# State-space scan, attention and a mixture of experts in one kernel: alpha scaled later, wqkv split earlier, the experts' 64-row products made for two items at a time

### Which function is being tuned?

```python
x = x + _L0_conv_ref(_gn(x), ...)     # x: (4, 192, 32, 32); selective scan in 4 directions, layer norm, gelu
t = _to_tokens(x)                     # (4, 1024, 192)
t = t + _L1_attn_ref(_ln_t(t), Wqkv, Wproj, bproj, alpha)
t = t + _L1_ffn_ref(_ln_t(t), gate_w, gate_b, w1, b1, w2, b2)
x = _from_tokens(t, x)

# attention, 6 heads of 32
a = relu(q @ k.T * scale)
a = a / (sum(a, -1) + 1e-5)
attn = alpha * a + (1.0 - alpha) * (q @ k.T * scale) / N
out = (attn @ v) @ Wproj.T + bproj

# experts, 4 of them, the gates keep the top 2; all four are computed for all tokens
h = gelu(einsum('bsd,edh->ebsh', x, w1) + b1)      # 192 -> 768
y = einsum('ebsh,ehd->ebsd', h, w2) + b2           # 768 -> 192
out = einsum('bse,ebsd->bsd', masked, y)
```

### What does the change do?

Three edits. In the norm phase the two splits go ahead of `invert(1)` in both norms, and no longer behind `gelu(1)`. In attention VectorE scales alpha's columns, and waits for the loads of alpha and of the projection weights, behind its first jobs. In the experts' phase the pB matmuls of an even item are left until the odd item after it, and then those of both items are made in a row behind the odd item's pA. No product is added or taken away.

```diff
--- before.py
+++ after.py
@@ -949,9 +949,9 @@
             else:
                 invert(0)
                 squares(1)
+            split(0)
+            split(1)
             if ffn is not None:
-                split(0)
-                split(1)
                 act.wait_ge(norm_done, 1)
                 for i, (_, n) in enumerate(CT):
                     nc.scalar.activation(ffn["xh"][i][0:n, 0:L].bitcast(F32R), image(i, 0), ACT.Copy).then_inc(x_high, 1)
@@ -960,7 +960,7 @@
                 gelu(0)
                 gelu(1)
                 nc.scalar.preload_act_table_set("natural_log_exp_and_others")
-            for n in range(0 if ffn is None else 2, len(splits)):
+            for n in range(2, len(splits)):
                 split(n)
             if x1 is not None:
                 copy_mean(2)
@@ -1398,12 +1398,7 @@
             for i in range(2):
                 nc.vector.memset(kvd[i][:], 0.0).then_inc(set_done, 1)
             nc.vector.memset(qf[1][CT[1][1]:, :], 0.0).then_inc(set_done, 1)
-            dve.wait_ge(al_in, 3 * DMA)
-            for i in range(2):
-                nc.vector.tensor_scalar(lin_c[i][:], lin_c[i][:], -1.0 / L, 1.0 / L, ALU.mult, ALU.add).then_inc(linc_done, 1)
-            dve.wait_ge(linc_done, 2)
             dve.wait_ge(set_done, 3)
-            dve.wait_ge(w_in, 4 * DMA)
 
             def job(b, kind):
                 number = NUMBER[(b, kind)]
@@ -1513,6 +1508,11 @@
 
             for b, kind in FIRST:
                 job(b, kind)
+            dve.wait_ge(al_in, 3 * DMA)
+            for i in range(2):
+                nc.vector.tensor_scalar(lin_c[i][:], lin_c[i][:], -1.0 / L, 1.0 / L, ALU.mult, ALU.add).then_inc(linc_done, 1)
+            dve.wait_ge(linc_done, 2)
+            dve.wait_ge(w_in, 4 * DMA)
             for g in range(B * STEPS + 1):
                 if g < B * STEPS:
                     relu(2 * g)
@@ -1694,10 +1694,13 @@
                 for half in range(2):
                     nc.tensor.matmul(pA[e % 2][:, half * HALF:(half + 1) * HALF], w2[:, e, t, 0:128],
                                      hid[n % 3][:, half * HALF:(half + 1) * HALF], start=(t == 0), stop=(t == HT - 1))
-                for half in range(2):
-                    last = nc.tensor.matmul(pB[e % 2][half * BLK:(half + 1) * BLK, :], w2[:, e, t, 128:C],
-                                            hid[n % 3][:, half * HALF:(half + 1) * HALF], start=(t == 0), stop=(t == HT - 1))
-                last.then_inc(y_full, 1)
+                if n % 2:
+                    for m in (n - 1, n):
+                        e, t = divmod(m, HT)
+                        for half in range(2):
+                            last = nc.tensor.matmul(pB[e % 2][half * BLK:(half + 1) * BLK, :], w2[:, e, t, 128:C],
+                                                    hid[m % 3][:, half * HALF:(half + 1) * HALF], start=(t == 0), stop=(t == HT - 1))
+                        last.then_inc(y_full, 1)
 
             def body(b, first):
                 if not first:
```

### What did one profiled run look like?

One profiled execution on the slowest core, in us unless ns is written; L12 is line 12 of the kernel. 1 busy time (PEld: TensorE's weight loads), 2 busy tenths in 40 slices (PEclk: granted clock), 3 DMA queues, 4 the chain that ended last, 5 costly groups with the idle time before them and its releaser, 6 DMA issues. The chain is left out here.

```text
span 2525.0 us, 26930 instructions
## 1 busy us (share of the span) xinstructions
PE 2267.2 (90%) x9570; PEld 994.0 (39%) x9570; DVE 1678.8 (66%) x1275; ACT 1058.8 (42%) x1196; POOL 1286.5 (51%) x552
## 2 busy tenths in 40 slices
PE   7988889977899888998776689999998999999998
PEld 3433233322333223332222145454542555555554
DVE  4699999999998999989999744545545211011111
ACT  3445454544654445555443545444543311111111
POOL 0689999899998999989998200000002200000000
PEclk9998999999999989999899889999997999999999
DMA  3121111122111112211111331333223102010100
GB/s 89 45 49 42 34 43 36 42 51 59 42 34 44 34 42 51 59 42 34 42 34 34 114 77 39 84 75 92 60 66 105 52 13 59 17 50 25 50 25 12
DMA packets 43618, 126.06 MB, mean 50 GB/s; under 512 B 11288, under 2 KB 12248, under 8 KB 43352
## 3 DMA queue, kind: packets, MB, share of 16 engines
q1 hardware_dynamic: 43480, 124.32, 19.9%
HBM read 32.99 MB, written 9.50 MB: 17 GB/s over the span
## 5 line engine op out<-in xcount | busy, mean ns | idle before, releaser
L704 POOL TENSOR_TENSOR hc<-hst,bc 128x1024 f32<-128x1024 f32 x384 | 907.9, 2384 | 112.6 <-DVE hst L641 110.9
L641 DVE TENSOR_TENSOR_SCAN hst<-pda,dbu 128x1024 f32<-128x1024 f32 x384 | 874.3, 2277 | 7.1 <-DVE dbu L632 5.9
L495 ACT ACTIVATE pda<-pda,a_neg 128x1024 f32<-128x1024 f32 x384 | 416.1, 1086 | 434.3 <-PE pda L328 431.1
L632 DVE TENSOR_TENSOR dbu<-pdtu,bc 128x1024 f32<-128x1024 f32 x384 | 461.0, 1201 | 55.0 <-PE pdtu L315 54.5
L328 PE MATMUL pda<-pdt,sel 128*128 128x512 f32 x768 | 295.3, 467 | 106.7 <-DVE hst L641 105.7
L315 PE MATMUL pdtu<-pdu,sel 128*128 128x512 f32 x768 | 312.7, 489 | 59.3 <-DVE dbu L632 56.2
L356 PE MATMUL py<-hc,ssum 128*32 128x256 f32 x3072 | 350.2, 528 | 16.5 <-POOL hc L704 16.0
L1838 DVE SCALAR_TENSOR_TENSOR work<-pA,b,gA 128x1024 f32<-128x1024 f32 x16 | 20.5, 1284 | 459.3 <-PE pB L1698 452.4
L1742 ACT ACTIVATE hid<-ph,b 128x1024 f32<-128x1024 f32 x96 | 106.9, 1113 | 434.2 <-PE ph L1682 434.2
L328 PEld LDWEIGHTS pda<-pdt,sel 128*128 128x128 f32 x768 | 121.4, 199 | 366.7 <-DVE hst L641 265.7
L302 PE MATMUL pz<-xy,wbc 128*128 (+1 forms) x480 | 222.0, 549 | 7.8 <-ACT spR L455 2.6
(11 more groups left out here) (241 smaller groups left out, 2440.5 us busy)
## 6 DMA issues: line engine op xcount, KB each, us to landing
pdt<-tH SPq DMA_DIRECT2D x48, 256.0 KB, 3.6
pdt<-tL SPq DMA_DIRECT2D x48, 256.0 KB, 4.3
pdu<-spW SPq DMA_DIRECT2D x48, 256.0 KB, 4.3
pdu<-spL SPq DMA_DIRECT2D x48, 256.0 KB, 4.5
stack<-hi SPq DMA_DIRECT2D x64, 128.0 KB, 2.4
stack<-lo SPq DMA_DIRECT2D x64, 128.0 KB, 2.4
gA<-gates_scratch SPq DMA_DIRECT2D x16, 512.0 KB, 4.2
udup<-xy SPq DMA_DIRECT2D x24, 256.0 KB, 4.7
```

Source lines behind the costliest of these rows:

```text
L495: nc.scalar.activation(pda[u % 2][:], pda[u % 2][:], ACT.Exp, scale=a_neg[:, g:g + 1]).then_inc(decay_done, 1)
L632: nc.vector.tensor_tensor(dbu[u % 3][:], pdtu[:], bc[:, k, 0, :], ALU.mult).then_inc(dbu_done, 1)
L641: nc.vector.tensor_tensor_scan(o(hst[u % NH_ST]), o(pda[u % 2]), o(dbu[u % 3]), 0.0, ALU.mult, ALU.add).then_inc(scan_done, 1)
L704: nc.gpsimd.tensor_tensor(hc[u % N_HC][:], hst[u % NH_ST][:], bc[:, k, 1, :], ALU.mult).then_inc(hc_done, 1)
```

### What were the times without the change?

| | |
|---|---|
| median of 3 runs | 2519.79 us (2516.14 to 2526.13) |
| profiled execution | 2526.83 us, its span 2525.0 us |
| TensorE busy | 2267.2 us, 90% of the span |
| VectorE, ScalarE, GpSimd busy | 66%, 42%, 51% |
| experts' phase, from start to start of two items' pB | 5.70 us (2208.42 to 2214.12) |
| experts' phase, from start to start of two hidden matmuls | 0.23 us |
| window 1864 to 2500 us | TensorE busy 619.40 of 636 us, granted clock 0.98 |
| window 1405 to 1473 us (`scan_norm`) | TensorE busy 49.91 of 68 us, VectorE 49.41, ScalarE 40.24, granted clock 0.78 |
| ScalarE's first copy `hi<-pj` in attention | 1476.41 us, 0.60 us long |
| splits of wqkv on ScalarE | 1441.82 us, 1.26 us long |

### What happened to the run time?

The edit saved 1.0% of the run time.

| | median | runs | profiled execution, its span |
|---|---|---|---|
| before | 2519.78 us | 2516.14 to 2526.13 | 2526.83 us, 2525.0 us |
| after | 2496.07 us | 2493.82 to 2499.97 | 2499.97 us, 2498.2 us |

The ratio is 0.9896, with a 95% interval of 0.9868 to 0.9923. That is faster by 1.04%, 26 us at the ratio and 23.7 us between the medians; 16.3 us were forecast.

A forecast was written before the change was run, and what follows sets the result against it. The prediction took TensorE in the expert stage, 96 items long, to set the kernel's end. Its terms 10.6 + 2 + 3.5 + 0.3, about 16 us, led from 2519.8 to 2503.5 us, range 2496 to 2512.

The forecast's parts named there:

- the price of one such visit: Experts' phase: going from pA into pB and out costs TensorE 0.22 us, paid 48 times instead of 96, saving 10.6 us.
- the way in: Experts' phase: pB's four records take 1.01 us against 0.90 us, half of pA's time; the 0.11 us is entry cost.
- the way out: Experts' phase: the next two hidden products take 0.57 us where 0.46 is usual; the 0.11 us is exit cost.
- a small gap ahead of pB: Experts' phase: may add up to 0.09 us each time, 4 us more; the sum counts 2 us.
- The GELU did not become a wait: Experts' items without pB: the GELU ends 0.49 us before pA does, so no new TensorE wait follows.
- Alpha's scaling: Start of attention: moved back, VectorE starts its first job about 3.6 us earlier; 3 to 4 us saved, 3.5 in the sum.
- a wait of 0.8 us: Start of attention: what TensorE still waits, some 0.8 us, after alpha's scaling is moved back; it had stood 3.95 us.
- perhaps 1 more: Start of attention: perhaps 1 us more saved if TensorE's clock stays up.
- The splits of wqkv: Norm phase: two splits, 1.26 us, fit into ScalarE's 3.05 us idle ahead of the second variance; gain 0 to 0.3 us.
- VectorE's pace: Norm phase: where the splits leave, the stage goes on at this pace, so their move gives only 0 to 0.3 us.
- The other side: Experts' phase: successive items' pB halves stop overlapping, a pair takes 3.6 us instead of 2.02, kernel near 2590; slower: chance 0.04.

### Why the prediction had the direction and the main mechanism, but gave 16 us where 24 to 26 came

The forecast was 2503.5 us, 16.3 us less than before, with a range of 2496 to 2512. The median after is 2496.07 us, at the range's very edge, and the ratio of 0.9896 (0.9868 to 0.9923) puts the gain at 26 us of 2519.78, to 2493.6 us, which lies outside it. The kernel was forecast faster by over 0.5%, and it is.

**The main cause: in the experts' phase TensorE goes from its 128-row products into pB and back half as often.** Before, each of 96 items went from 128-row products (pA) to 64-row products (pB) and back. Made for two items at a time, the pair of items takes 11.02 us in place of 11.39. With this edit alone on the kernel before, the experts' phase took 541.2 us in place of 558.7, and the kernel 2508.3 against 2524.9 us. With the products at the same point but a pA put between the two pB, the two items took 11.38 us again and the phase 558.4 us. Between that kernel and the one after the change only the number of visits to pB differs. The Trainium skill, TensorEngine Tiling (Array Packing), section Key Properties, says "Mode switching requires drain"; for pB the traces agree, with a weight load that starts only together with its product and 0.37 us for one visit.

A narrower product alone does not cost this. At the start of attention before, the products on high and low parts go from 128 rows to 64, and the first narrow load comes 0.23 us ahead of its product, with no gap in the starts:

```profile
1485.89 0.39 PE L1242 MATMUL pj<-xnb,wqkv_low 128*128 128x512 f32 x1
1485.89 0.13 PEld L1242 LDWEIGHTS pj<-xnh,wqkv_high 128*64 128x64 f32 x1
1486.12 0.40 PE L1242 MATMUL pj<-xnh,wqkv_high 128*64 128x512 f32 x1
...
1486.35 0.39 PE L1242 MATMUL pj<-xnh,wqkv_low 128*64 128x512 f32 x1
```

Attention's output projection has one 64-row product at a time, and like pB it is not split into high and low parts. There the load does wait for its product, and the scores ahead of it take 1.13 us (1633.78 to 1634.91) where they take 1.03 us (1623.89 to 1624.92) ahead of a 128-row projection:

```profile
1633.78 1.19 PE L1209 MATMUL pscore<-stack 128*128 128x512 f32 x4
...
1634.91 0.19 PEld L1271 LDWEIGHTS pj<-o,wp 128*64 128x64 f32 x2 [0.36 <-issue]
```

So the two halves of pB side by side are not needed for a cost, and the kind of operands may matter. No run changes one of these alone, and what makes the change costly stays open.

**The step that missed most: the price of one such visit.** The forecast took 0.11 us for the way in and 0.11 us for the way out, 0.22 us times 48, 10.6 us, and allowed 2 of 4 possible us for a small gap ahead of pB. The way out was right: from the first hidden product behind pB to the next it is 0.34 us, where 0.23 is usual, before and after. The way in was taken as what pB needs over half of pA's 1.80 us. But pA's 1.80 us held the gap ahead of pB already: a pA with no pB behind it takes 1.72 us (its 1.95 us to the second hidden product, less 0.23). And eight pB records take 1.86 us, four take 1.01, so the second set costs 0.85 us and not 0.90, and the first pays 0.16 us on top. In all it is 0.08 + 0.16 + 0.11 = 0.35 us by these rounded pieces, 0.37 us by the period of two items. For 48 visits the phase gave 17.6 us, against the 12.6 us forecast. Half of something is a poor price for a marginal product when the something contains the overhead that is being looked for.

**The GELU did not become a wait, as forecast.** In an item without pB the forecast gave the GELU pA's 1.80 us; it was 1.72 us, to 2185.98 (from 2184.26). The GELU ends at 2185.57 (2184.46 and 1.11), the weight load of the next product starts at 2185.63 while pA is still running, and no start comes late.

**Alpha's scaling: 3.5 us forecast, 5.3 us measured.** VectorE's wait for the load of alpha was named rightly, and with the scaling alone moved back the stretch from attention's first product to its first score took 21.11 us in place of 26.42. Two sizes were off. TensorE was to keep a wait of 0.8 us; it kept 0.20. VectorE gives the bank back by the time it starts the second of its two instructions (the first ran from 1471.75 to 1472.44, the second started at 1472.48, TensorE went on at 1472.56), not when both are done. And the products behind the wait were slow: before, the granted clock was 0.57 from 1481.68 to 1485.50; after, it was 1.00 from 1472.56 to 1475.50. The first line is before, the second after:

```profile
1481.68:1485.50 3.82, 3.82 (x10) 3.05 (x11) 2.54 (x4) 0.60 (x1) 0.00 (x0) 0.57 0.00 0
```

```profile
1472.56:1475.50 2.94, 2.94 (x12) 2.15 (x12) 2.52 (x4) 1.04 (x2) 0.00 (x0) 1.00 0.05 1
```

(The columns are the stretch, its length, the busy time with the instructions of PE, PEld, DVE, ACT and POOL, the granted clock, and the DMA share and GB/s.) 0.57 over that stretch is a mix of the two levels, 2.4 GHz at its start and then 1.2 GHz: eight products from 1482.28 on started 0.39 to 0.43 us apart in place of 0.23. The forecast had this at "perhaps 1 more". With 16 extra products in the wait, and VectorE as late as before, the clock stayed at 1.00 and the stage was 1.57 us shorter, 24.85 us in place of 26.42; that kernel was run once.

**The splits of wqkv: 0 to 0.3 us forecast, 2.4 us and more measured from the residual additions on.** Here the mechanism was missed. The forecast looked only at ScalarE's 1.26 us of copies, and these cost that stretch nothing. It did not look at GpSimd's two subtractions, which follow the copies. Before, they fell on VectorE's residual additions, whose eight took 11.58 us beside them and take 9.15 us without them. With the copies early but the subtractions held until the additions ran, the additions took 11.60 us and the subtractions 4.61 us in place of 2.79. The forecast said that where the splits leave, the stage goes on at VectorE's pace. That was true, and VectorE's pace was what changed. In the whole kernel with this edit alone nothing of it could be seen: ratio 1.0000 (0.9985 to 1.0015). The Trainium skill, SBUF — State Buffer, section Who interferes with whom, says that a VectorE instruction with two inputs in SBUF contends with a GpSimd instruction that reads SBUF; the additions have both inputs in SBUF, and the traces agree.

**The other side did not come.** Halves of pB from successive items, which add into one bank, were to lose their overlap and cost 1.6 us a pair in the worst case. Eight records took 1.86 us, so the overlap stayed.

**The sum.** By stretches the three edits give 17.6, 5.3 and 2.4 us, 25.3 us. From the start of the additions to attention the profiled executions with early splits and early subtractions were 2.5, 3.6 and 3.8 us shorter. What is above 2.4 points to TensorE's clock: the second set of the 16 records in which TensorE makes the layer norm's mean took 2.06 us in the last two, at a granted clock of 1.00 after the change, and 3.75 us in the first, at 0.51. Why it was low there stays open. In the profile after, the experts' phase gave only 15.9 of its 17.6 us: behind the gates the granted clock was 0.50 from 1961.5 to 1964.3 us. The kernel with the early splits alone had such a dip too, with pB as before (its phase took 560.4 us in place of 558.7), and the kernel with the experts' edit alone had none, so the dip does not belong to that edit. The three edits measured alone as whole kernels, 0.9952, 0.9976 and 1.0000, add up to 0.72%, less than the 1.04% of all together. Their intervals allow both, and no run here settles that difference.

### What carries over to other kernels?

Look at the weight loads of TensorE where products of another shape begin: a load that starts only together with its product, with idle time before it and nothing awaited, marked the price of the change here, and a load that came a product ahead marked that there was none. Where it is marked, put products of one shape in a row, across items if the buffers allow it, and count a marginal product by a longer run of them, not by half of a neighbour. When work is moved, follow everything that hangs on its signal: here the copies that were moved cost nothing, while the subtractions that follow them on GpSimd had slowed VectorE. And an idle stretch of TensorE may cost more than its length, in the clock of what follows.

### What was not expected of the hardware?

A visit of TensorE to pB costs 0.37 us beside the products, and it shows in three places: 0.08 us ahead of it, 0.16 us in it, 0.11 us behind it. The change to 64-row products on high and low parts in attention cost nothing on the way in. VectorE and GpSimd together lost more than they overlapped in work: 2.44 us on VectorE (11.60 against 9.16) and 1.82 us on GpSimd (4.61 against 2.79), for 2.79 us of GpSimd's work; where the subtractions stood before, it was 2.43 us and 0.99 us (3.78 against 2.79). After a wait of 3.95 us at the start of attention the first two products still ran near full pace (0.33 and 0.27 us to the next start), and the next eight at about half; after a wait of 0.2 us, or of 0.33 us behind the extra products, none was slow. The same scan, unchanged, took up to 10 us more or less from one profiled execution to another.
